# Node blocks spread over four loops of a graph network instead of one

**Profile.** The page is one execution under the profiler, slowest core; times in us unless marked ns, Lnnn a source line. Parts: engine busy times, 40 slices in busy tenths (PEclk is TensorE's granted clock), DMA queues, the critical chain, the costliest instruction groups (busy, mean ns, idle before and its releaser), DMA issues. The chain is left out here.

```text
span 4130.7 us, 54586 instructions
## 1 busy us (share of the span) xinstructions
PE 2782.7 (67%) x13712; PEld 1920.8 (47%) x13712; DVE 2518.7 (61%) x4680; ACT 1648.0 (40%) x3810; POOL 2168.7 (53%) x2149
## 2 busy tenths in 40 slices
PE   3667951455454667887999999968698788732332
PEld 3666630222223555664555555536576555422222
DVE  5887531888886444665999999966433333343433
ACT  2444231343332003565888888831122233311111
POOL 3777776777774772003771000000177676577777
PEclk9777555767676667887999999977766699955555
DMA  4877111222222333567332223214456455422221
GB/s 117 220 215 215 64 38 43 62 73 64 73 64 57 81 77 84 130 133 160 113 97 99 92 99 101 95 41 94 95 147 155 129 139 137 109 52 53 53 53 32
DMA packets 901944, 408.55 MB, mean 99 GB/s; under 512 B 644320, under 2 KB 824022, under 8 KB 901857
## 3 DMA queue, kind: packets, MB, share of 16 engines
q1 hardware_dynamic: 837868, 379.90, 35.2%
q0 software_dynamic: 64000, 27.78, 3.2%
HBM read 256.36 MB, written 182.59 MB: 106 GB/s over the span
## 5 line engine op out<-in xcount | busy, mean ns | idle before, releaser
L1210 POOL DMA_INDIRECT g_W<-d,pos x400 | 423.0, 1058 | 956.3 <-DMA g_W<-s 840.8
L893 POOL DMA_INDIRECT at_W<-in_x,at_idx x400 | 448.9, 1122 | 118.9 <-issue 110.9
L2856 POOL DMA_INDIRECT rows<-d,pos x200 | 207.7, 1038 | 409.0 <-DMA rows<-s 346.7
L2709 PE MATMUL ou_pA<-ident,ou_W 128*128 128x128 f32 x200 | 55.1, 432 | 348.4 <-DMA ou_W<-d,pos 346.8
L482 POOL DMA_INDIRECT where<-mg_stage_v,mg_stage_i x200 | 238.8, 1194 | 71.0 <-issue 54.9
L958 PE MATMUL at_pA<-ident,at_W 128*128 128x128 f32 x200 | 45.2, 367 | 336.4 <-DMA at_W<-in_x,at_idx 335.7
L1210 POOL DMA_INDIRECT me_W<-d,pos x200 | 206.6, 1033 | 99.2 <-issue 60.7
L1210 POOL DMA_INDIRECT ou_W<-d,pos x200 | 202.7, 1013 | 87.7 <-issue 60.7
L497 POOL DMA_INDIRECT mg_stage_v<-where,mg_stage_i x200 | 208.1, 1040 | 71.8 <-issue 54.9
L2770 DVE TENSOR_TENSOR_SCAN ou_T<-same,ou_T,ou_pA 64x512 f32<-64x512 f32 (+1 forms) x50 | 63.6, 1272 | 281.2 <-PE ou_pA L2709 279.2
L2656 POOL DMA_INDIRECT out<-ou_F,put x200 | 201.4, 1007 | 61.1 <-issue 61.1
(11 more groups left out here) (458 smaller groups left out, 8460.8 us busy)
## 6 DMA issues: line engine op xcount, KB each, us to landing
de_X<-x SPq DMA_DIRECT2D x98, 256.0 KB, 3.9
out<-de_O SPq DMA_DIRECT2D x98, 256.0 KB, 2.2
mg_x<-in_x SPq DMA_DIRECT2D x97, 256.0 KB
x<-mg_z SPq DMA_DIRECT2D x97, 256.0 KB, 3.6
x1T<-mg_zt SPq DMA_DIRECT2D x97, 256.0 KB, 5.5
de_XF<-x1T SPq DMA_DIRECT2D x97, 256.0 KB, 4.1
at_V<-mlp SPq DMA_DIRECT2D x100, 128.0 KB
s<-g_HS SPq DMA_DIRECT2D x50, 256.0 KB
```

Of the source, the lines that this page charges most:

```text
L893: gp.indirect_dma_start(out=W[w][b][:, (2 * t + h) * C:(2 * t + h + 1) * C], out_offset=None, in_=a["x"], in_offset=bass.IndirectOffsetOnA ...
L1210: nc.gpsimd.indirect_dma_start(out=slot(w, b, t), out_offset=None, in_=table, in_offset=bass.IndirectOffsetOnAxis(ap=k.pos[:, c:c + 1], ax ...
L2709: i = t.transpose(pA[b][:, n * P:n * P + P], W[w][b][:, n * P:n * P + P], k.ident[:, :])
L2856: nc.gpsimd.indirect_dma_start(out=k.rows[:, c * C:c * C + C], out_offset=None, in_=k.d2, in_offset=bass.IndirectOffsetOnAxis(ap=k.pos[:, ...
```

**Starting point.**

- time, median of 3 runs: 4127.61 us (4123.43 to 4133.88)
- the profiled execution's own time: 4132.43 us
- its span: 4130.7 us
- TensorE busy: 2782.7 us, 67% of the span
- VectorE busy: 2518.7 us, 61%
- ScalarE busy: 1648.0 us, 40%
- GpSimd busy: 2168.7 us, 53%
- stores of node blocks (`de_O`), first and last: 1965.2 and 2738.4 us

**Task.**

```python
def _L2_gnn_ref(h, src, dst, W, b):           # attention, one logit per edge
    ...
    return jax.ops.segment_sum(h[src] * alpha, dst, num_segments=n)

def _L3_gnn_ref(x, edge_index, W1, b1, W2, b2, W3, b3):
    # self loops are added to the edges, norm = dinv[src] * dinv[dst]
    h = jax.nn.relu(_gcn_conv(x, src, dst, norm, W1, b1, n))   # 64 -> 128
    h = jax.nn.relu(_gcn_conv(h, src, dst, norm, W2, b2, n))   # 128 -> 128
    h = _gcn_conv(h, src, dst, norm, W3, b3, n)                # 128 -> 64
    return jax.nn.softmax(h, axis=1)

x = _layernorm(x + _L2_gnn_ref(x, src, dst, ...))
x = _layernorm(x + _L3_gnn_ref(x, edge_index, ...))
```

**Modification.** Of the 98 node blocks, 68 leave the node stage: 23 go into the loop of the first convolution, 22 into that of the second and 23 into the first part of the output stage, one block per iteration in a single lane. The node stage keeps 30 blocks, that is 15 pairs in place of 49, and takes four `dots` per turn of its loop in place of two. The steps of a block are interleaved by hand with the steps of the edges, and each block is spread over three iterations (x, y, z). The first convolution puts both of its products into one pair of PSUM tiles (`pB`) to make room for the lane's. The output stage is cut in two: a first part that gathers, scans and multiplies, and keeps its sums in SBUF (`G3`), and a second that takes the softmax and the norm and scatters. Before the second part GpSimd waits until all blocks are stored. Core of the diff; `gcn2_stage`, ScalarE's orders and the rest of the output stage are changed in the same way:

```diff
+BLOCKS_G1, BLOCKS_G2, BLOCKS_OU = 23, 22, 23
+BLOCKS_BESIDE = BLOCKS_G1 + BLOCKS_G2 + BLOCKS_OU
...
+def by_two(eng, step):
+
+    step(0, 0)
+    step(1, 1)
     with eng.Fori(0, ITERS // 2 - 1) as j:
-        step(2 * j + 2, 0, True)
-        step(2 * j + 3, 1, True)
-    step(ITERS - 1, 0, False)
+        step(2 * j + 2, 0)
+        step(2 * j + 3, 1)
+    step(ITERS - 1, 0)
...
+class LaneOrder:
+
+
+    def __init__(self, lane, first, count):
+        self.lane, self.first, self.count = lane, first, count
+
+    def of(self, q):
+
+        return tuple(q - d if 0 <= q - d < self.count else None for d in range(3))
+
+    def run(self, eng, step):
+
+        last = self.count - 2 + self.count % 2
+        for q in range(3):
+            step(q, q % 2, *self.of(q))
+        with eng.Fori(0, (last - 2) // 2) as j:
+            step(2 * j + 3, 1, 2 * j + 3, 2 * j + 2, 2 * j + 1)
+            step(2 * j + 4, 0, 2 * j + 4, 2 * j + 3, 2 * j + 2)
+        for q in range(last + 1, ITERS):
+            step(q, q % 2, *self.of(q))
+
+    def run_queue(self, sp, step):
+
+        even = (self.count - 3) // 2 * 2
+        for q in range(2):
+            step(q, q)
+        with sp.Fori(0, even // 2 - 1) as j:
+            step(2 * j + 2, 0)
+            step(2 * j + 3, 1)
+        for q in range(even, ITERS):
+            step(q, q % 2)
+
+    def load(self, sp, i, w):
+        if not isinstance(i, int) or i < self.count:
+            self.lane.sp_load(sp, i, w, i + self.first)
+
+    def store(self, sp, i, out):
+        if not isinstance(i, int) or 0 <= i < self.count:
+            self.lane.sp_store(sp, i, i + self.first, out)
+
+    def stored(self, eng):
+        eng.wait_ge(self.lane.o_out, 16 * self.count)
...
@@ gcn1_stage
-        pS = [g.ps(f"pS{b}", [P, CT * H]) for b in range(2)]
-        pD = [g.ps(f"pD{b}", [P, CT * H]) for b in range(2)]
+        pB = [g.ps(f"pB{b}", [P, CT * H]) for b in range(2)]
+        lane = DenseLane(nc, g, k, 7)
+        beside = LaneOrder(lane, 0, BLOCKS_G1)
...
+                def step(q, w):
+                    more = not isinstance(q, int) or q + 2 < ITERS
+                    if more:
+                        load(q + 2, w)
+                    beside.load(sp, q + 2, w)
+                    if more:
+                        row_in(q + 2, w)
+                    store(q)
+                    beside.store(sp, q - 2, out)
+
                 for q in range(2):
                     load(q, q, used=False)
                     row_in(q, q, used=False)
-                with sp.Fori(0, ITERS // 2 - 1) as j:
-                    for w in range(2):
-                        q = 2 * j + w
-                        load(q + 2, w)
-                        store(q)
-                        row_in(q + 2, w)
-                load(ITERS - 1, 0)
-                store(ITERS - 3)
-                row_in(ITERS - 1, 0)
-                store(ITERS - 2)
-                store(ITERS - 1)
+                    beside.load(sp, q, q)
+                beside.run_queue(sp, step)
+                beside.stored(sp)
...
+                def step(q, w, x, y, z):
+                    turn(q, w, 0)
+                    if x is not None:
+                        lane.pe_product(pe, x, w, None)
+                    turn(q, w, 1)
+                    source(q, w, 0)
+                    if y is not None:
+                        lane.pe_turn3(pe, y, 1 - w)
+                    if x is not None:
+                        lane.pe_sums(pe, x)
+                    if y is not None:
+                        lane.pe_first(pe, y)
+                    source(q, w, 1)
+                    if x is not None:
+                        lane.pe_upright(pe, x)
+                    if y is not None:
+                        lane.pe_second(pe, y)
+                    target(q, w, 0)
+                    if y is not None:
+                        lane.pe_third(pe, y)
+                    target(q, w, 1)
+                    if y is not None:
+                        lane.pe_zback(pe, y)
+
+                beside.run(pe, step)
...
+                def step(q, w, x, y, z):
+                    if z is not None:
+                        lane.dve_max(dve, z)
+                        lane.dve_less(dve, z)
+                    if x is not None:
+                        lane.dve_clamp(dve, x)
+                    scan(q, w, 0)
+                    if z is not None:
+                        lane.dve_esum(dve, z)
+                        lane.dve_recip(dve, z)
+                    scan(q, w, 1)
+                    if z is not None:
+                        lane.dve_soft(dve, z)
+                    if x is not None:
+                        lane.dve_scale(dve, x)
+                    if z is not None:
+                        lane.dve_mix4(dve, z, w)
+                    if x is not None:
+                        lane.dve_mix2(dve, x, w)
+                    done(q, 0)
+                    if z is not None:
+                        lane.dve_sumsq4(dve, z)
+                    if x is not None:
+                        lane.dve_sumsq2(dve, x)
+                    if z is not None:
+                        lane.dve_norm4(dve, z)
+                    done(q, 1)
+                    if x is not None:
+                        lane.dve_norm2(dve, x, w)
+
+                beside.run(dve, step)
...
@@ output_stage
+        G3 = g.sb("G3", [P, NT * C])
...
-                gather(0)
-                gather(1)
                 for q in range(ITERS):
-                    if q + 2 < ITERS:
-                        gather(q + 2)
+                    gather(q)
+                beside.stored(pool)
+                for q in range(ITERS):
                     scatter(q)
...
+                def keep(q, b):
+                    act.wait_ge(e["totals"], last_of(q, b))
+                    s.activation(G3[:, bass.ds((2 * q + b) * (CT * C), CT * C)], pO[b][:, :], ACT.Copy)\
+                        .then_inc(e["kept"], 1)
...
+                beside.run(act, step)
+                by_two(act, finish)
...
@@ dense_stage
-        pairs = (D_FULL + 1) // 2
-        assert D_FULL % 2 == 1 and pairs % 2 == 1
+        pairs = (D_FULL + 1 - BLOCKS_BESIDE) // 2
+        assert (D_FULL + 1 - BLOCKS_BESIDE) % 2 == 0 and pairs % 2 == 1
...
-                half = pairs // 4 - 1
+                trips = pairs // 2 - 2
+                assert 4 * trips + 1 <= ITERS
                 step(0, None, None, 0)
                 step(1, 0, None, 1)
                 step(2, 1, 0, 0)
                 dots(0, 0)
-                with dve.Fori(0, half) as j:
+                with dve.Fori(0, trips) as j:
                     step(2 * j + 3, 2 * j + 2, 2 * j + 1, 1)
-                    dots(2 * j + 1, 1)
+                    dots(4 * j + 1, 1)
+                    dots(4 * j + 2, 0)
                     step(2 * j + 4, 2 * j + 3, 2 * j + 2, 0)
-                    dots(2 * j + 2, 0)
-                dots(ITERS - 2, 1)
-                dots(ITERS - 1, 0)
-                with dve.Fori(0, half) as j:
-                    step(2 * j + (2 * half + 3), 2 * j + (2 * half + 2), 2 * j + (2 * half + 1), 1)
-                    step(2 * j + (2 * half + 4), 2 * j + (2 * half + 3), 2 * j + (2 * half + 2), 0)
+                    dots(4 * j + 3, 1)
+                    dots(4 * j + 4, 0)
                 step(pairs - 2, pairs - 3, pairs - 4, 1)
                 step(pairs - 1, pairs - 2, pairs - 3, 0)
                 step(None, pairs - 1, pairs - 2, 1)
                 step(None, None, pairs - 1, 0)
+                for q in range(4 * trips + 1, ITERS):
+                    dots(q, q % 2)
```

More of the change, by code:

```diff
@@ new lines, in target @@
+                def target(q, w, b):
+                    pe.wait_ge(e["summed"], last_of(q, b))
+                    pe.wait_ge(e["relu_s"], last_of(q, b))
+                    for n in range(CT):
+                        t.matmul(pB[b][:, n * H:n * H + H], T[w][b][:, n * P:n * P + P], k.w1[:, :],
+                                 start=n == 0, stop=False, skip_group_check=True)
+                    for n in range(CT):
+                        i = t.matmul(pB[b][:, n * H:n * H + H], rr[w][b][:, n * P:n * P + P], b1,
+                                     start=False, stop=n == CT - 1, skip_group_check=True)
+                    i.then_inc(e["product_d"], 1)
@@ new lines, in step @@
+                def step(q, w, x, y, z):
+                    flat(q, w, 0)
+                    if x is not None:
+                        lane.act_relu(act, x)
+                        lane.act_square(act, x)
+                    if y is not None:
+                        lane.act_flat3(act, y)
+                    flat(q, w, 1)
+                    if z is not None:
+                        lane.act_exp(act, z)
+                    if y is not None:
+                        lane.act_hidden(act, y)
+                    if x is not None:
+                        lane.act_log(act, x)
+                    relu(q, 0)
```

(240 more changed lines are left out.)

316 lines of the change are left out of this document (144 added, 172 removed).

**Predicted.** The prediction took the node stage as bound by TensorE, 771.9 us busy in 808, and summed 4128 - 510 + 105 + 130 + 95 to about 3945 us, 8 times in 10 between 3860 and 4050.

**Outcome.** Run time went down by 7.2%.

The changed kernel takes 3831.88 us (median of 8 runs, 3812.8 to 3847.17) where the kernel before takes 4125.52 us (8 runs in the same comparison, 4107.68 to 4145.55): a ratio of 0.9282, 95% interval 0.9253 to 0.9311, or 294 us less. The profiled execution has a span of 3841.0 us; that of the kernel before had 4130.7 us.

A forecast was written before the change was run, and what follows sets the result against it.

The forecast's parts named there:

- the sign: Whole kernel: faster by over 0.3% with chance 0.89, within 0.3% 0.02, slower by over 0.3% 0.09.
- The node stage saves about 510 us: Node stage: 15 pairs take 247 us, 200 gathers 262 us; with filling and draining about 300 us, saving about 510 us.
- The first convolution becomes bound by TensorE: First convolution: TensorE sets about 15.5 us an iteration in place of 11, adding about 105 us.
- The bare sum in the forecast: First convolution, per iteration: nearer 7 us of its own TensorE work at full clock, with a block's 7.9 us.
- The second convolution needs 10.8 + 7.9 = 18.7 us per iteration: Second convolution: 10.8 us of TensorE at clock 0.95 plus a block's 7.9, in place of 13 us, adding about 130 us.
- one lane's chain can't be hidden: Output's first part: dependent steps not fully hidden, about 14.5 us an iteration, 360 us; whole output stage about 95 us more.
- the 11 us of TensorE that the forecast had: Output's first part: about 11 us of TensorE per iteration, beside 10.5 us of gathers.
- The second part takes 275 us, as forecast: Output's second part: 200 scatters, now behind all gathers, take 265 to 280 us.
- TensorE's clock might stay near 0.65: All three loops: 22.7 us an iteration adds about 260, 230 and 300 us, time about 4400 us; slower had chance 0.09.

**Why the sign and the mechanism were right and the size was not.**

The main cause of the measured 294 us: 68 blocks of independent work left a stage in which each cost 7.6 us (515 us in all) for three loops that had engines to spare, where a block adds 3.4, 6.0 and 1.5 us. The new order of the loops is only a small part of it: with the loops reordered, the output split and no block in them, the kernel took 22 us less than before, a ratio of 0.9948 (0.9912 to 0.9985), against 0.9282 (0.9253 to 0.9311) with the blocks.

Point by point, with the forecast of 3945 us in a range of 3860 to 4050 us, which the time of 3832 us missed on the fast side:

- **The node stage saves about 510 us, down to about 300 us, held by its gathers.** Right: 515 us less, and the stage is now as long as its 200 gathers and what drains behind them: the gathers start between 1915.3 and 2190.3 us and the last block is stored at 2212.5 us, 297 us in all, where before it was stored at 2738.4 us.
- **The first convolution becomes bound by TensorE at about 15.5 us per iteration, 105 us more.** Right in mechanism, too long by 26 us. From the 41st to the 185th gather an iteration takes 14.4 us, and the loop grew by 78.6 us. The bare sum in the forecast, 7 + 7.9 = 14.9, is 0.6 us under the 15.5, a margin that no row gave; and both of its terms, made from busy times, were too long. In an iteration at full clock (2605.8 to 2619.9 us) the loop's own groups of TensorE instructions take 6.6 us and the block's 7.5, each from its start to the start of the next. Doubling transposes worth 21.8 us of TensorE lengthened this loop by 18.2 us, while one more ScalarE pass or two more VectorE passes per block added nothing. That shows TensorE as the limit for the most part.
- **The second convolution needs 10.8 + 7.9 = 18.7 us per iteration, 130 us more.** TensorE as the limit was right, the terms too long, by 28 us: 17.2 us, and 102.2 us more. No margin was in this sum; its two terms came from busy times, 10.8 us of a loop that waits and 7.9 of the node stage. In one iteration of the full loop (3050.3 to 3067.5 us) the loop's own groups take 9.9 us start to start and the block's 7.3. The loop before was also not at a limit of TensorE or of gathers: TensorE waited 39 us in it for VectorE, and in the new order, without blocks, it is 30 us shorter (298.3 us against 328.2). This part of the change was not seen in the forecast. The loop passed on 19.5 of 21.8 us of added TensorE time; two more VectorE passes per block added 14.9 us and one more ScalarE pass none, so its chain through VectorE is nearly as tight.
- **In the output's first part one lane's chain can't be hidden, so 14.5 us per iteration and 95 us more.** This is the step with the largest error, 44 us. The chain is there, but its length was guessed and not added up. One more ScalarE pass of about 0.62 us per block lengthened this part by 14.8 us over 23 blocks, 0.64 each, so the chain of TensorE and ScalarE steps does set it; but an iteration is 11.6 us long, hardly more than the 11 us of TensorE that the forecast had, and 1.2 us longer than without blocks (10.5 us, eight gathers). The part takes 308.7 us, not 360. The second part takes 275 us, as forecast (265 to 280).
- **TensorE's clock might stay near 0.65 and make the kernel slower.** It didn't. With the blocks the granted clock was 0.93 over the first convolution (0.98 inside it), 0.98 over the second and 0.94 in the output's first part: 2.4 GHz nearly throughout. Before, the first convolution had 0.65, a mixture of 1.2 and 2.4 GHz, the second 0.95, and the whole output stage 0.50, which is 1.2 GHz.

The errors are 5 us (node), 26, 28 and 44: 103 of the 113 us between forecast and measurement; the rest lies in rounding (the forecast's terms add up to 3948), between executions and ahead of the node stage's gathers. So the steps that failed are the lengths of the three loops. All three erred the same way: two got a margin that no row supports, 0.6 us an iteration in the first convolution and about 3 us in the output's first part, and in the convolutions the TensorE terms were read as busy time (7.9 us for a block, 10.8 for the second convolution's own work) where a full loop pays 7.3 to 7.5 and 9.9. The range, built around that sum, was off as a whole.

The clock helps to explain why the first convolution took its blocks for 3.4 us each and not for the 7.5 us of TensorE that each brings. A weight load and a multiplication of that loop's own edges, before (TensorE on `g_pD`: min/median/max ns, first and last start us):

```profile
L2411 PEld LDWEIGHTS g_pD<-w,g_T x400: 186/333/338, 2994.4 to 3261.7; 128*128 128x128 f32 x134
L2411 PE MATMUL g_pD<-w,g_T x400: 274/421/584, 2994.4 to 3261.9; 128*128 128x128 f32 x134
```

and the same after (on `g_pB`):

```profile
L2461 PEld LDWEIGHTS g_pB<-w,g_T x400: 186/192/333, 2476.3 to 2817.3; 128*128 128x128 f32 x134
L2461 PE MATMUL g_pB<-w,g_T x400: 272/275/582, 2476.5 to 2817.5; 128*128 128x128 f32 x134
```

The medians fall from 333 to 192 ns and from 421 to 275 ns, so the loop's own work shrank when the blocks stood beside it. The new order of the loop did not do that: with no block in it, the median stayed at 421 ns and the clock at 0.68. In a loop held by gathers at 11.1 us per iteration (without blocks, from the 41st to the 185th gather) this slow work had cost nothing, and so its shrinking made room: by an estimate from these rows, 11.1 less 6.6 us, or 4.5 us of a block's 7.5, leaving 3.0 where 3.4 were paid. The Trainium skill says in "TensorE: Matmul & The Clock Gate", "What's actually happening", that the default state is throttled and activity releases the throttle. The trace agrees: the same edge products run at 0.65 to 0.68 without blocks beside them and at 0.93 with them, and the output's second part, in which TensorE does nothing, shows 0.50.

What was not tried: whether the clock alone, with the blocks' other work left out, would give the same room. Why the first convolution had a lower clock before than the second is open too. The rows show that TensorE was busy for 201.55 of the 220 us from 3000 to 3220 in the first, at 0.66, and waited for gathered rows up to 3.5 us at a time, and that it was busy for 221.11 of the 260 us from 3290 to 3550 in the second, at 0.99, and waited mostly for VectorE, 1.0 us at most.

**What to carry to other kernels.**

A loop held by issues or gathers gives room for independent work, and the price of that work there is what it adds to the loop's new limit, not its busy time: 1.5 to 6.0 us here for blocks that cost 7.6 us on their own. Add up the engine that becomes the limit and the chain of dependent steps separately, and take the longer; margins that no row supports, and busy times that are too long, put into each of several loops, make one large error in one direction. Price TensorE work by start-to-start times in a full loop at the clock that the loop will have, not by busy time or durations in a loop that waits.

**What the runs showed of the hardware.**

- Eight fp32 transposes of 128x128 took 1.70 us start to start at a granted clock of 0.50, at the start of the output stage (3281.01 to 3282.71 us), but 0.88 us in a full loop at 1.00. A price from the first misled one of the expectations by a factor of two.
- TensorE's modelled busy share said 100% inside both convolutions. With 0.87 us of transposes added to each iteration, an iteration of the second grew by 0.88 us, but one of the first by 0.71: a busy share of 100% is near the limit, not always at it.
- TensorE's two 64-row halves appear to work at once. In the output loop a block's first product (two matmuls of 64x128 by 64x512, one in each half, in four records) has 1.08 us in the chain of waits and the second (two of 128x128 by 128x512, also four records) 2.00 us. Having fewer rows does not by itself save this: in the first convolution eight records of 64x128 by 64x128, all in the same half, take 1.16 us, as eight with 128 rows do. The Trainium skill says in "TensorEngine Tiling (Array Packing)", "Key Properties", that different tiles can execute their weight loads and matmuls in parallel; the trace agrees, with 1.08 us against 2.00.
